# First attention of a long transformer kernel: q and k kept as two fp32r parts instead of three bf16 parts, score products paired in the row halves, single steps in place of double ones

## The edit

q and k are cut into two parts of type fp32r, a high and a low one, so a score needs three products of parts, stacked in 48 rows, with three more for the maximum in the second pass. The first 1024 keys stand in rows 0 to 50 and the other 1024 in rows 64 to 114, and q stands in both. The order of first-pass tiles is such that neighbours come from different halves of the rows; a chunk is now 512 columns from each half, and the exponents go to a ring with two planes. The steps of TensorE are single, with at most one value product each. The low part is made by one VectorE operation that reads the PSUM bank, in place of three operations on VectorE or on GpSimd with ScalarE. The maxima of the 4 extra queries come from products in plain float32, as the operands are read with that type there. Rows of q and of the maxima are loaded twice, once for each half.

```diff
+ROWS = 3 * DA
+MAXED = ROWS + 3
...
-CHUNK = 1024
-CHUNKS = NK * TQ // CHUNK
-NS = HA * NK * TX // CHUNK
-BANKS = [(qb, c) for qb in range(BLOCKS) for c in range(L // 512)]
+NH = NK // 2
+CHUNK = 512
+CHUNKS = NH * TQ // CHUNK
+NS = HA * NH * TX // CHUNK
+BANKS = [(qb, c) for qb in range(BLOCKS) for c in (0, 2, 1, 3)]
...
-RING = 6 * TX
-assert len(BANKS) == PER_STEP * CHUNKS and NS * CHUNK == HA * NK * TX and DEN[0] * DEN[1] == TX
+RING = 3 * TX
...
-        n = min(TX - q, 512 - s % 512)
-        yield s % CHUNK // 512, s % 512, b // NK, b % NK, q, n
+        n = min(TX - q, end - s)
+        for half in range(2):
+            yield half, s % CHUNK, b // NH, b % NH + NH * half, q, n
...
+def value_products():
+    due, done, last = {}, 0, {}
+    for n in range(-LEAD, NS + 8):
+        due[n] = None
+        g = done // NK
+        if done < min(HA * NK, 2 * blocks_done(max(n, 0))) and (done % NK or n > last.get(g - 1, n - 2) + 1):
+            due[n] = divmod(done, 2)
+            last[g] = n
             done += 1
-    return due
+    assert done == HA * NK
+    return due, last
...
-    parts = {n: nc.dram_tensor(n + "_parts", [2, 3, 128, w], BF16, kind="Internal").ap() for n, w in (("q", TX), ("k", L))}
-    stage = [S0.raw[:, i * 768:i * 768 + 768].bitcast(BF16).rearrange("p (t n) -> p t n", t=3) for i in range(4)]
...
+    parts = {n: nc.dram_tensor(n + "_parts", [2, 2, 128, w], F32, kind="Internal").ap() for n, w in (("q", TX), ("k", L))}
...
-    qp = [sb(f"qp{i}", [128, TX], BF16) for i in range(3)]
-    kp = [sb(f"kp{i}", [128, L], BF16) for i in range(3)]
+    qp = [sb(f"qp{i}", [128, TX], F32R) for i in range(3)]
+    kp = [sb(f"kp{i}", [128, NH * 128], F32R) for i in range(3)]
...
-    pr = sb("pr", [128, RING])
+    pr = sb("pr", [128, 2, RING])
...
-            eng.matmul(bk, qp[s][0:96, qb * 128:qb * 128 + 128], kp[s][0:96, c * 512:c * 512 + 512], start=True, stop=True).then_inc(full, 1)
+            r, o = 64 * (c // 2), c % 2 * 512
+            eng.matmul(bk, qp[s][r:r + ROWS, qb * 128:qb * 128 + 128], kp[s][r:r + ROWS, o:o + 512], start=True, stop=True).then_inc(full, 1)
...
-                m = eng.matmul(w[:, o:o + w_], kp[s][0:99, kb * 128:kb * 128 + 128], qp[s][0:99, q:q + w_],
+                r, kc = 64 * bk, kb % NH * 128
+                pe.wait_ge(s_row[s], ROW * (g // 3 + 1))
+                pe.wait_ge(s_rowx, 32 * (g + 1))
+                m = eng.matmul(w[:, o:o + w_], kp[s][r:r + MAXED, kc:kc + 128], qp[s][r:r + MAXED, q:q + w_],
...
-                m = eng.matmul(po[32 * j:32 * j + 32, 0:NP4], v_all[:, first:first + 32], pr[:, o:o + NP4],
+                m = eng.matmul(po[32 * j:32 * j + 32, 0:NP4], v_all[:, first:first + 32], pr[:, half, o:o + NP4],
...
-                m = eng.matmul(bk[32 * j:32 * j + 32, :], qp[s][0:96, TX - 32:TX], kp[s][0:96, j * 512:j * 512 + 512], start=True, stop=True, skip_group_check=True)
+                r, o = 64 * (j // 2), j % 2 * 512
+                m = eng.matmul(bk[32 * j:32 * j + 32, :], qp[s][r:r + ROWS, TX - 32:TX].bitcast(F32), kp[s][r:r + ROWS, o:o + 512].bitcast(F32), start=True, stop=True, skip_group_check=True)
...
-        for steps in stretches(NS + 4):
-            two = [m for m in steps if 0 <= m < NS]
-            passes = [what for m in steps for what in first_pass(m)]
-            ahead = 2 if len(due.get(steps[0] - 2, ())) < 2 else 1
-            for m, of_chunk in zip(two, (passes[:2], passes[2:2 + ahead])):
-                for what in of_chunk:
-                    scores(*what)
-                chunk(m)
-            for what in passes[2 + ahead:] if two else passes:
+        for n in range(-LEAD, NS + 8):
+            for what in first_pass(n):
                 scores(*what)
-            for m in steps:
-                if m in units:
-                    work[units[m][0]](units[m])
-                if rows_at(m) is not None:
-                    rows(rows_at(m))
-                if extra_at(m, EXTRA_TURNED) is not None:
-                    extra_turned(extra_at(m, EXTRA_TURNED))
-            for m in two:
-                bands(m)
-            for b in due[steps[0]]:
-                values_product(b)
-            for m in steps:
-                if extra_at(m, EXTRA_SCORES) is not None:
-                    extra_scores(extra_at(m, EXTRA_SCORES))
+            if 0 <= n < NS:
+                chunk(n)
+            if n in units:
+                work[units[n][0]](units[n])
+            if rows_at(n) is not None:
+                rows(rows_at(n))
+            if extra_at(n, EXTRA_TURNED) is not None:
+                extra_turned(extra_at(n, EXTRA_TURNED))
+            if 0 <= n < NS:
+                bands(n)
+            if due[n] is not None:
+                values_product(*due[n])
+            if extra_at(n, EXTRA_SCORES) is not None:
+                extra_scores(extra_at(n, EXTRA_SCORES))
...
-            eng.activation(tmp[m % 4][:, 0:w], banks[i][:, 0:w], ACT.Identity, bias=bias[n][:, c:c + 1]).then_inc(s_whole, 1)
-            eng.activation(stage[m % 4][:, 0, 0:w], banks[i][:, 0:w], ACT.Identity, bias=bias[n][:, c:c + 1]).then_inc(s_free[i], 1)
+            eng.activation(stage[m % len(stage)][:, 0, 0:w], banks[i][:, 0:w], ACT.Identity, bias=bias[n][:, c:c + 1]).then_inc(s_high, 1)
...
+            both = wide[n % 2][:, :].rearrange("p (h n) -> p h n", h=2)
+            t = eng.activation(pr[:, :, o:o + w], both[:, :, 0:w], ACT.Exp, scale=0.25)
             if w < CHUNK:
-                t = eng.activation(pr[:, 0:CHUNK - w], wide[n % 2][:, w:CHUNK], ACT.Exp, scale=0.25)
+                t = eng.activation(pr[:, :, 0:CHUNK - w], both[:, :, w:CHUNK], ACT.Exp, scale=0.25)
...
-            eng.tensor_tensor(less_k[:, 0:w], tmp[m % 4][:, 0:w], z[:, 0, 0:w], ALU.subtract).then_inc(s_kstep, 1)
-            dve.wait_ge(s_kstep, 2 * n + 1)
-            eng.tensor_copy(z[:, 1, 0:w], less_k[:, 0:w]).then_inc(s_kstep, 1)
-            dve.wait_ge(s_kstep, 2 * n + 2)
-            eng.tensor_tensor(z[:, 2, 0:w], less_k[:, 0:w], z[:, 1, 0:w], ALU.subtract).then_inc(s_klo, 1)
+        def project(what):
+            m, (i, k), w = PROJECTS.index(what), turns[what], width(what[1], what[3])
+            high, low = (stage[m % len(stage)][:, t, 0:w] for t in range(2))
+            dve.wait_ge(s_high, m + 1)
+            eng.scalar_tensor_tensor(low, banks[i][:, 0:w], bias[what[1]][:, what[2]:what[2] + 1], high.bitcast(F32), ALU.add, ALU.subtract).then_inc(s_free[i], 1)
...
-            eng.tensor_tensor(less[:, 0:w], tmp[m % 4][:, 0:w], z[:, 0, 0:w], ALU.subtract).then_inc(s_lostep, 1)
-            pool.wait_ge(s_second, n + 1)
-            eng.tensor_tensor(z[:, 2, 0:w], less[:, 0:w], z[:, 1, 0:w], ALU.subtract).then_inc(s_lo, 1)
...
-            for p, j, n in ((0, 0, 3), (1, 3, 2), (2, 5, 1)):
-                eng.dma_start(qp[s][16 * j:16 * j + 16 * n, :], parts["q"][c, 0:n, r0:r0 + 16, :].rearrange("t r l -> r t l")).then_inc(s_pack[s], 16)
-                eng.dma_start(kp[s][16 * j:16 * j + 16 * n, :], parts["k"][c, p, r0:r0 + 16, :].unsqueeze(1).to_broadcast([16, n, L])).then_inc(s_pack[s], 16)
+            sp.wait_ge(s_kones, 2)
+            q, k = (parts[n][c, :, r0:r0 + 16, :] for n in "qk")
+            for half in range(2):
+                r, keys = 64 * half, slice(half * NH * 128, (half + 1) * NH * 128)
+                for dst, src in ((qp[s][r:r + 32, :], q[:, :, :].rearrange("t r l -> r t l")), (qp[s][r + 32:r + 48, :], q[0, :, :]),
+                                 (kp[s][r:r + 32, :], k[0, :, keys].unsqueeze(1).to_broadcast([16, 2, NH * 128])), (kp[s][r + 32:r + 48, :], k[1, :, keys])):
+                    eng.dma_start(dst.bitcast(F32), src).then_inc(s_pack[s], 16)
...
-            for p in range(3):
-                eng.dma_start(qp[s][96 + p:97 + p, 0:TQ], row[BLOCKS * p:BLOCKS * p + BLOCKS, :]).then_inc(s_row[s], 16)
+            for half in range(2):
+                for p in range(3):
+                    r = 64 * half + ROWS + p
+                    eng.dma_start(qp[s][r:r + 1, 0:TQ].bitcast(F32), row[BLOCKS * p:BLOCKS * p + BLOCKS, :].bitcast(F32)).then_inc(s_row[s], 16)
```

## What the kernel has to compute

```python
Q = split_heads(x @ Wq.T + bq)          # 16 heads of 16 dimensions, 2048 keys
K = split_heads(x @ Wk.T + bk)
V = split_heads(x @ Wv.T + bv)
scores = jnp.einsum('bhqd,bhkd->bhqk', Q, K) / math.sqrt(hd)
scores = scores + prior_lambda * _gaussian_mask(Lx)[None, None, :, :]
attn = jax.nn.softmax(scores, axis=-1)
out = jnp.einsum('bhqk,bhkd->bhqd', attn, V)
```

## Where the time went without the edit

| | before |
|---|---|
| median of 3 runs | 1002.15 us (999.46 to 1004.3) |
| profiled execution, its own time | 1003.45 us |
| its span, slowest core | 1001.7 us (cores from 982.2 to 1001.7) |
| PE busy | 913.9 us, 91% |
| DVE busy | 762.0 us, 76% |
| ACT busy | 592.8 us, 59% |
| POOL busy | 307.1 us, 31% |

### Its profile

One profiled execution on the slowest core, in us unless ns is written; L12 is line 12 of the kernel. 1 busy time (PEld: TensorE's weight loads), 2 busy tenths in 40 slices (PEclk: granted clock), 3 DMA queues, 4 the chain that ended last, 5 costly groups with the idle time before them and its releaser, 6 DMA issues. The chain is left out here.

```text
span 1001.7 us, 19804 instructions; the slowest of 8 cores (982.2 to 1001.7 us)
## 1 busy us (share of the span) xinstructions
PE 913.9 (91%) x7302; PEld 564.3 (56%) x7302; DVE 762.0 (76%) x1836; ACT 592.8 (59%) x1059; POOL 307.1 (31%) x376
## 2 busy tenths in 40 slices
PE   3899999999999999999998688998889889997887
PEld 2544333334344343343433576887778778886786
DVE  5777777788888788888840578998786588997864
ACT  2443555566666566666676345887753448887631
POOL 2551110100110111010000246888320158885240
PEclk9876888899999899999999899999999999999999
DMA  7522011111112421111100135645320236545000
GB/s 196 136 91 46 5 29 32 30 42 46 46 41 52 109 54 49 46 47 52 24 8 8 38 101 138 154 107 121 110 71 8 66 92 146 146 100 145 9 16 32
DMA packets 57327, 69.82 MB, mean 70 GB/s; under 512 B 13747, under 2 KB 39054, under 8 KB 57230
## 3 DMA queue, kind: packets, MB, share of 16 engines
q1 hardware_dynamic: 57230, 68.55, 26.8%
HBM read 31.15 MB, written 8.67 MB: 40 GB/s over the span
## 5 line engine op out<-in xcount | busy, mean ns | idle before, releaser
L701 ACT ACTIVATE a_pr<-a_w 128x1024 f32<-128x1024 f32 (+9 forms) x289 | 264.3, 960 | 145.9 <-PE a_w L565 143.2
L799 DVE TENSOR_REDUCE a_mx<-a_b 128x1 f32<-128x512 f32 x338 | 218.0, 684 | 35.9 <-PE a_b L537 35.3
L537 PE MATMUL a_b<-a_kp,a_qp 96*128 96x512 bf16 x551 | 196.2, 403 | 8.4 <-DVE a_mx L799 4.2
L554 PE MATMUL a_w<-a_qp,a_kp 99*128 99x512 bf16 (+36 forms) x832 | 182.7, 327 | 7.2 <-ACT a_pr L701 3.9
L584 PE MATMUL a_po<-a_pr,a_v 128*32 128x289 f32 x2048 | 160.6, 424 | 0.1
L806 DVE CUSTOM_DVE_ANT_0 a_junk<-a_b,a_gw 128x512 bf16<-128x512 f32 x184 | 126.1, 685 | 20.2 <-PE a_b L537 13.7
L554 PEld LDWEIGHTS a_w<-a_qp,a_kp 99*128 99x128 bf16 x832 | 73.9, 101 | 105.7 <-ACT a_pr L701 33.8
L537 PEld LDWEIGHTS a_b<-a_kp,a_qp 96*128 96x128 bf16 x551 | 45.5, 99 | 106.5 <-issue 66.3
L1361 PE MATMUL l_G<-l_weights,l_hT 128*128 128x512 f32 x342 | 89.0, 405 | 2.6 <-DVE l_hT L1557 2.4
L1736 POOL TENSOR_TENSOR l_p<-l_p,l_rc 128x512 f32<-128x512 f32 (+1 forms) x72 | 85.2, 1209 | 12.6 <-DVE l_rc L1629 12.6
L1499 ACT ACTIVATE l_p<-l_p,l_nm 128x256 f32<-128x256 f32 (+1 forms) x144 | 71.4, 498 | 27.2 <-DVE l_nm L1620 26.9
(11 more groups left out here) (241 smaller groups left out, 1553.2 us busy)
## 6 DMA issues: line engine op xcount, KB each, us to landing
l_keys<-l_queries SPq DMA_DIRECT2D x114, 128.0 KB
l_queries<-l_queries SPq DMA_DIRECT2D x76, 128.0 KB, 2.4
k_parts<-raw SPq DMA_DIRECT2D x8, 384.0 KB, 2.7
a_kp<-k_parts SPq DMA_DIRECT2D x16, 192.0 KB, 3.3
raw<-in_wqkv SPq DMA_DIRECT2D x6, 512.0 KB, 5.4
raw<-in_w SPq DMA_DIRECT2D x2, 1408.0 KB, 8.0
a_rt<-in_rotary SPq DMA_DIRECT2D x19, 128.0 KB, 2.6
scaled_tables<-a_rt SPq DMA_DIRECT2D x19, 128.0 KB, 2.0
```

What stands on the lines that cost most here:

```text
L537: eng.matmul(bk, qp[s][0:96, qb * 128:qb * 128 + 128], kp[s][0:96, c * 512:c * 512 + 512], start=True, stop=True).then_inc(full, 1)
L554: m = eng.matmul(w[:, o:o + w_], kp[s][0:99, kb * 128:kb * 128 + 128], qp[s][0:99, q:q + w_], start=bk not in begun, stop=True, skip_group ...
L701: t = eng.activation(pr[:, o:o + w], wide[n % 2][:, 0:w], ACT.Exp, scale=0.25)
L799: t = eng.tensor_reduce(mx[g % 2][:, qb, c:c + 1], banks[i], X, ALU.max)
```

## A guess before measuring

TensorE was taken to bound the first attention at 1.60 us a step, and VectorE after the change at 1.42 us: 1002 - 49 (steps) - 5 (start) - 4 (slow stretch) + 2 (float32, DMA) = 946 us, range 922 to 984 us.

## Timing with the edit

The edit cost 1.9% of the run time.

The changed kernel takes 1021.17 us (median of 4 runs, 1017.57 to 1034.98), beside 1000.81 us before (999.38 to 1004.3). The ratio is 1.0186, with a 95% interval from 1.0136 to 1.0236: slower, and the forecast was 946 us. The ratio is taken over fast runs alone, those in which no die was held at a lower clock, so it is not the quotient of the two medians. The slowest core of the profile went from 1001.7 to 1015.8 us, and all eight are longer (994.2 to 1015.8 us). What comes after the first attention did not move: from the last exponent to the end core 0 takes 454.5 us before and 454.8 us after.

A forecast was written before the change was run, and what follows sets the result against it.

The forecast's parts named there:

- TensorE sets the pace before.: First attention, 200 to 300 us: TensorE busy 49 of every 50 us, VectorE 43, ScalarE 33.
- Each pair takes about as long as one product; that takes roughly 0.4 us from TensorE's 1.6 us.: First attention: products in the two row halves run side by side, each pair some 0.35 to 0.4 us.
- The value products stay.: TensorE in the first attention: the value products are unchanged while the score products get shorter.
- 1.60 us a step: First attention before: 1328 value records of 150 to 450 us, read as 187 steps of 1024 columns.
- VectorE then sets the pace, at 1.42 us.: First attention after: VectorE's unchanged 1.34 us a step plus some waits; about 270 steps gain 0.18 us each, 49 us.
- The slow stretch, clock 0.72 to 0.82, gains 4 us more.: 50 to 200 us, with VectorE busy only 38 of 50 us: gains more than the mean, some 4 us extra.
- The start gains 5 us.: Start of the kernel: the three-step splitting, with ScalarE and GpSimd handing parts over, goes away, saving some 5 us.
- More DMA for the doubled rows takes back about 2 us with the float32 products.: Doubled row loads and 16 plain float32 extra-query products together cost about 2 us.
- The way to the other side: Halves not side by side, TensorE keeps 1.6 us, more shape changes, float32 adds 1 us a head: about 1015 us; slower 0.08.

## Review

### Why the prediction was wrong

**The main cause of the slower time is new gaps of TensorE once a head, and the loss of its clock after them.** The paired products did make TensorE's work shorter, but by 0.07 us a step and not by the 0.4 us of the forecast, and the gaps took more than that. The rows with the negative maxima are loaded twice, once for each half of the rows, by six DMAs issued in turn on one queue instead of three. They arrive late, and TensorE idles for them 13 times in 400 us, 10.4 us in all on core 1, where before it never did. Behind 18 of the 105 such gaps of the eight cores the granted clock fell from 1.00 to 0.50, that is from 2.4 to 1.2 GHz, and stayed there for up to 31 us. These stretches are 273 of the 405 us that the eight cores together spent at half clock between 100 and 500 us; another 99 us began behind waits for a bank that VectorE freed late, most of them one wait a core of VectorE for the denominators (1.7 to 3.2 us), which the kernel before had too.

On the slowest core 25 steps ran at half clock in 2.45 us each, beside 1.53 us at the full clock, which is 23 us. With the first pass started two steps earlier and the reciprocals two steps later, so that neither rows nor denominators are waited for, the same paired products gave a ratio of 0.987 (0.980 to 0.994) to the kernel before instead of 1.019, and the half-clock steps fell to 0 to 4 on seven of eight cores. Of the 42 us between these two kernels in 250 steps of core 2 (1.643 against 1.474 us) some 14 are the shorter full-clock step (1.530 to 1.474 us), where the waits and what they delay were, and 28 are the steps at a lower clock. That the gaps bring the falls is shown by taking them away and by adding them; why most of them bring none, no run shows.

One wait removed was not enough. With the first pass two steps earlier alone the rows were in time, but VectorE then waited 1.3 us a head for the denominators and TensorE for VectorE's bank; the ratio was 1.011. And the kernel before, given six row loads but nothing else of the change, became 2.0% slower (0.7 to 3.3%), so the loads alone are able to do harm of that size. There most of it was the waits themselves (18.6 us of the 25 us that core 0 lost in 250 steps), and less of it the clock.

Point by point:

- *"TensorE sets the pace before."* Right: it is busy 49.7 of 50 us on core 6 at the full clock, VectorE 43.2.
- *"Each pair takes about as long as one product; that takes roughly 0.4 us from TensorE's 1.6 us."* This step, the first from which the gain comes, failed. The halves can run side by side: the second product of a first-pass pair starts 0.004 us after the first, in the median. This is as the Trainium skill has it ("TensorE: Matmul & The Clock Gate", Part 3, The mechanism: starts 4 ns apart for tiles in different row groups). But the forecast priced them by the lengths of records (0.61 us for two score products), and these overlap: one product's record is 0.38 to 0.39 us, and the next one starts 0.22 us after it. What counts is the time from start to start. It was 0.22 us for a bf16 product of 512 columns, so 0.44 us for two, and is 0.333 us for the pair. So 0.11 us is saved per pair, not 0.2. With the first-pass products cut to 256 columns the pair took 0.220 us, which puts 0.107 us of it down as a fixed price, if the rest goes in line with the columns. Nor is every pair one: in 59 of 140 on core 6 the second product started later than 0.01 us, mostly some 0.34 us, behind the first, as it had to wait until VectorE freed a bank.
- *"The value products stay."* They cost more. After a value product the next score product starts 0.336 us later, and single steps have this once for each product, where double ones had it once for two: 0.615 us a product instead of 0.556. (Between two groups of four value records it is 0.24 us.) In the kernel before, the way from a score product to the prior's products took 0.310 us in the same manner, where the next score product started after 0.217 to 0.227 us. The Trainium skill says that a change of the tiling mode drains TensorE ("TensorEngine Tiling (Array Packing)", Key Properties); these longer times, 0.336 and 0.310 us, stand just where the shape changes, and so agree; that it is a drain, the trace doesn't tell. The extra queries' products in plain float32 and other small products rose from 0.031 to 0.078 us a step.

The sum on core 6 at the full clock, made from start-to-start times of TensorE's records between 240 and 480 us, by the kind that starts, per step:

```
                              before   change   both waits given time
first-pass scores             0.524    0.366    0.369 us
chunks                        0.456    0.493    0.424
prior                         0.037    0.052    0.063
values                        0.493    0.545    0.546
rest                          0.031    0.078    0.072
step                          1.540    1.534    1.474
```

So TensorE was relieved of 0.07 us a step (1.540 to 1.474), not 0.4, and in the change as it stands the late rows took most of that back (chunks: 0.493 in place of 0.424 us).

- *"1.60 us a step", from which the gain of 0.18 us a step is taken.* Too high for a base: it is the mean of core 5 from 150 to 450 us, and there 50 us ran at a clock of 0.82. At the full clock core 5 took 1.534 us a step. So even with VectorE's 1.42 us the sum would have had 270 x 0.11 = 31 us in place of 49 us, and what the slow stretch gains was in part counted twice.
- *"VectorE then sets the pace, at 1.42 us."* Wrong, since TensorE's part did not shrink below it. With VectorE reading only half of each tile, and its busy time down from 45 to 29 of 50 us, the step was 1.459 us, beside 1.473 us of the kernel with both waits given time; core 6 took 965.5 and 964.4 us. So VectorE's load does not set the pace: a third less of it gave 0.014 us. It still makes TensorE lose some time at the banks, as the pairs that start apart show (39 of 156 with half of the maximum, 58 of 160 with the whole).
- *"The slow stretch, clock 0.72 to 0.82, gains 4 us more."* The level of 0.81 did go from the first attention, and it had cost some 10 us on core 2 (42 steps of 1.768 instead of 1.532 us). But half clock came there, which is worse. With both waits given time the level of 0.81 was back on two cores, so the change as such had not removed it. The forecast held the clock for given, and no term of the sum was for it.
- *"The start gains 5 us."* It did not, where the clock was equal: the first exponent came at 86.9 us before and at 86.8 us after on core 6, and on core 0 at 87.2 and 88.8 us.
- *"More DMA for the doubled rows takes back about 2 us with the float32 products."* It was counted as traffic, and it was a latency on the path of each head: six issues in a row, 0.7 to 0.8 us each, where there were three. This is the term that turned the sign: with these waits out of the way (and those for the denominators, which came when the rows were moved) the ratio was 0.987.
- The way to the other side was named with about the right time, 1015 us, but in the main a wrong cause: it had the halves not side by side and TensorE at its 1.60 us. The waits for banks that it named are there, but they leave TensorE's part shorter than before, and neither the row waits nor the clock is in it. That the time came near is luck.

### What to carry to other kernels

When a load is doubled, look at the slack of the first thing that waits for it, and not at its bytes: six issues in a row of 0.7 to 0.8 us each made a head's first product late, and moving them ahead is one constant. After such a change look through the waits again, since the next one in line may take the place of the first, and look at the granted clock in fine stretches before the engine's busy share: 5.00 of 5 us busy at clock 0.50 is half an engine. Price packed or paired products by the time from start to start in a trace, with the change of shape counted, and not by their durations.

### What the runs showed of the hardware

- A gap of TensorE of 0.5 to 2.4 us stood ahead of 28 of the 29 falls of the clock in the change (eight cores, 100 to 500 us). Other kernels have such gaps ahead of falls too: 0.91 us on core 1 with the first pass two steps earlier, and 1.68 us in the kernel before with six row loads, on core 1:

```profile
260.14 0.55 PE L554 MATMUL a_w<-a_qp,a_kp 99*128 99x128 bf16 x2 [1.68 <-DMA a_qp<-a_row]
```

- Most such gaps are followed by no fall: 18 of the 105 row waits of the change were. Core 2 has nine row waits of 0.5 to 1.1 us between 250 and 500 us and no fall behind any of them; its one fall there, at 354.6 us, stands behind a wait of 1.14 us for a bank.
- How long the clock stays at half differs. With full-height bf16 products, double steps and six row loads it came back after 3 to 7 us in all 31 falls. With paired products and single steps it took 10 to 31 us in 19 of 29 falls of the change, though TensorE was busy 5.00 of 5 us, and 10 to 58 us in 13 of 35 with the first pass two steps earlier. Whether that is the pairing, the number format or the single steps is open: no run separated them.
- A pair of fp32r products in the two halves of the rows takes 0.333 us for 512 columns and 0.220 us for 256; one fp32r product over all 128 rows (in the local layers) is followed by the next after 0.235 us.
- With three banks between them, TensorE and VectorE are bound by the order of work as much as by its amount: two value products in a row make TensorE's part cheaper by 0.06 us a product and the step longer by 0.08 us.
